# VectorE's chunk work spread over steps, and the DFT steps run in pairs, in a two-layer convolution kernel

## The chip, the cores and the metric

The kernel runs on one NeuronCore of a Trainium2 chip. The metric is the device time of one execution in microseconds (us). The engines are named as the profile names them: PE is TensorE (its weight loads are PEld), DVE is VectorE, ACT is ScalarE, POOL is GpSimd, SP is SyncE, which issues the DMAs.

## The reference

Sixteen images of 32 channels and 96x96 pixels pass through two residual layers.

```python
x = x + L0_conv(gn(x))      # gn: groups of 2 channels, no weights; 9x9 convolution, 32 -> 32
x = x + L1_conv(gn(x))
# L1_conv: 1x1 conv 32 -> 64; rfft2 of every 8x8 patch, * fft1; exact gelu of real and imaginary part;
#          * fft2, irfft2; 7x7 depthwise conv; exact gelu; 1x1 conv 64 -> 32
```

The output is the whole image in fp32, (16, 32, 96, 96).

## The kernel before, in words

**Passes and steps.** The program is a software pipeline over images. Pass `it` runs the 9x9 convolution of image `it` (`conv`), prepares the input of image `it+1` (`prep`), runs the patch transforms of image `it-1` (`spectral`) and the last projection of image `it-2` (`output`). There are 18 passes; all four stages run in passes 2 to 14, pass 15 has no `prep`, pass 16 no `conv` either. A pass is written as STEPS steps, and each engine's program is one hand-written list of the pieces of step 0, step 1, and so on. Engines run their lists in order and meet at semaphores.

**The convolution.** `conv_part` puts the 12 accumulations of an image (`ACCS`; two chunks of six transformed inputs, 27 matmuls each) over the steps by the table `CONV_WEIGHT`. `finished(n)` names the accumulations that end in step n. In every step half of the step's convolution matmuls stand ahead of the step's other PE work and half behind it. An accumulation a is added to the image by DVE (`add_product`, in `x1`), in a single step. Five accumulations ahead, input a+5 is made: DVE normalises a chunk (`normalise`, tile `xn`), DVE and POOL mix rows (`lean` and the four POOL mixes, tile `mix`), POOL or DVE forms `xt` (`transform`), ACT rounds it to `x_hi` (`split_high`) and POOL takes the rest into `x_lo` (`split_low`).

**The patch transforms.** Steps 9 to 17 hold the 1x1 convolution `win` (PE, then DVE adds a bias into `patches`; four PSUM banks in turn). From step 18 on, 16 groups of four channels go through: the DFT on PE into `two_ps` (step 18+m), the scale by fft1 on DVE (tile `yg`), gelu on ACT (`yg`), the product with fft2 on POOL (`yg`, semaphore `weighted`), the inverse DFT on PE into `inv_ps` (step 20+m), copies into `z` by DVE (channels of even number) and ACT (odd), a DMA for the borders, the depthwise convolution on PE (step 25+m) into `dw_ps`, of which there is one, and gelu on ACT into `pix`. PE waits for the second-last ACT result through `gelu2`: a depthwise group can't start before the `pix` of the group ahead of it is read out of `dw_ps`.

**Statistics.** `stats1` in steps 11 to 13 of DVE takes mean and variance of the next image's channels; PE averages them over a group with two small matmuls (`group_mean`, tile `dw_ps<-gn`), the first in step 15. The first convolution of the next image needs the result only in the following pass.

In the two lists that matter, PE's pieces of a step stand as

```python
if conv: conv_part(it, first, lo, mid)      # mid = (lo + hi) // 2
...                                         # projection, win
DFT of group n-18; inverse DFT of group n-20; depthwise group n-25
if conv: conv_part(it, first, mid, hi)
if prep and n == STATS_STEP + 2: group_mean(gn1[:, 0:1], 0, mean1, it + 2, gmean1)
```

Of the kernel before, what the change touches and what calls it, by code (L numbers as in the profile page):

```python
# [99 lines left out]
def build(nc, x, l0_weight, l0_bias, w_in, b_in, fft1, fft2, dw_taps, b_dw, w_out, b_out,  # L100
          c_dft, c_idft, c_ident, c_group, c_grid, out):
    ctx = ExitStack()
    with ctx:
# [121 lines left out]

        def ahead(it, n, conv, prep):

            todo = []
            for a in (finished(n) if conv else ()):
                if a + AHEAD < ACCS:  # L230
                    todo.append((it, a + AHEAD))
                elif prep:
                    todo.append((it + 1, a + AHEAD - ACCS))
            return todo
# [126 lines left out]
        def _(pool):  # L361
# [7 lines left out]

            def transform(i, a):  # L370
# [3 lines left out]
                near, far, even, odd = (mix[:, e] for e in range(4))  # L374
                if j == 0:
                    pool.wait_ge(xn_ready, CHUNKS * i + s + 1)
                    pool.wait_ge(bordered, BORDERS * i + (1 if s == 0 else BORDERS))
                    if s or not isinstance(i, int) or i > 0:
                        pool.wait_ge(xt_dve, DVE_PARTS * (CHUNKS * i + s))
                    pool.tensor_tensor(even, d[4], d[2], ALU.subtract).then_inc(mixed, 1)  # L380
                    pool.tensor_tensor(odd, d[3], d[1], ALU.subtract).then_inc(mixed, 1)
# [618 lines left out]
```

## Time and profile before

| | us |
|---|---|
| three runs: lowest, median, highest | 1971.85, 1973.57, 1974.59 |
| the profiled execution: its own time | 1969.43 |
| its span | 1967.2 |
| PE busy | 1762.6 (90%) |
| DVE busy | 1231.1 (63%) |
| ACT busy | 874.1 (44%) |
| POOL busy | 638.7 (32%) |

The profiled execution is 2.2 us longer than its span, and 4.1 us below the median of the three runs. Busy time counts an engine from an instruction's start to its end; matmuls overlap, so PE at 90% says only how long it was without any. "Granted clock" is the share of full speed that TensorE's clock had.

### The profile page before, as it was taken

How to read it: one execution, taken by the hardware profiler on the slowest of the kernel's cores; microseconds unless marked ns; L12 is line 12 of the kernel's file. 1: busy time of each engine (PE TensorE's matmuls, PEld its weight loads, DVE VectorE, ACT ScalarE, POOL GpSimd, SP SyncE). 2: the span in 40 equal slices, each digit the busy share in tenths (PEclk: the TensorE clock that was granted, in tenths of full speed). 3: DMA queues.
4: the chain of work that ended last, by engine and by line, in shares of the span. 5: the costliest groups of instructions: out<-in, count | busy, mean ns of one | idle time of the engine just before them, and what ended most of it. 6: DMA issues, size and time to landing. Idle time of an engine off the chain costs nothing.

```text
span 1967.2 us, 39601 instructions
## 1 busy us (share of the span) xinstructions
PE 1762.6 (90%) x14208; PEld 1472.1 (75%) x14208; DVE 1231.1 (63%) x2833; ACT 874.1 (44%) x1954; POOL 638.7 (32%) x683
## 2 busy tenths in 40 slices
PE   0398999999898999989999898999989999999997
PEld 0396877878777787877878787787877878788865
DVE  7757567574765757466574756757476574757563
ACT  2214536254352635436264443625535263444555
POOL 2324334152432414234141432414233241433221
PEclk9899999999999999999999999999999999999989
DMA  6121223323223332222324222332322323222232
GB/s 120 24 49 46 59 56 79 67 62 70 57 59 59 81 72 57 64 52 72 61 70 82 49 54 57 77 71 62 67 51 66 61 72 80 52 53 51 66 73 68
DMA packets 219803, 125.30 MB, mean 64 GB/s; under 512 B 118744, under 2 KB 217432, under 8 KB 217432
## 3 DMA queue, kind: packets, MB, share of 16 engines
q1 hardware_dynamic: 219608, 122.76, 28.5%
q8 instruction: 115, 1.88, 0.4%
q14 instruction: 80, 0.66, 0.1%
HBM read 23.59 MB, written 18.87 MB: 22 GB/s over the span
## 4 chain that ended last, share of the span: by engine, by line
PE 46%; issue 21%; POOL 15%; DVE 9%; ACT 5%; DMA 1%; SPq 0%; POOLq 0%; DVEq 0%; ACTq 0%
PE conv_ps L805 19%; POOL yg L412 9%; PE dw_ps L893 8%; PE inv_ps L828 6%; PE two_ps L818 3%; POOL x_lo L396 3%; PE two_ps L855 3%; DVE st L604 2%; PE inv_ps L855 2%; ACT yg L478 2%; PE two_ps L868 2%; ACT z L473 2%; PE inv_ps L878 2%; POOL xt L387 2%; ACT pix L483 1%
## 5 line engine op out<-in xcount | busy, mean ns | idle before, releaser
L805 PE MATMUL conv_ps<-x_hi,taps_lo 128*128 128x288 f32 x1728 | 571.6, 331 | 0.0
L805 PE MATMUL conv_ps<-x_hi,taps_hi 128*128 128x288 f32 x1728 | 542.1, 314 | 21.1 <-DVE taps_lo L763 21.1
L805 PE MATMUL conv_ps<-x_lo,taps_hi 128*128 128x288 f32 x1728 | 549.4, 318 | 0.0
L412 POOL TENSOR_TENSOR yg<-yg,fft_col 80x576 f32<-80x576 f32 x256 | 300.4, 1173 | 553.3 <-ACT yg L478 553.1
L473 ACT ACTIVATE z<-inv_ps 64x288 f32<-64x288 f32 (+2 forms) x768 | 302.8, 394 | 216.5 <-PE inv_ps L878 202.0
L709 DVE COPY z<-inv_ps 64x288 f32<-64x288 f32 (+2 forms) x768 | 331.0, 431 | 82.8 <-PE inv_ps L878 66.6
L805 PEld LDWEIGHTS conv_ps<-x_hi,taps_hi 128*128 128x128 f32 x1728 | 334.5, 194 | 53.6 <-issue 27.2
L805 PEld LDWEIGHTS conv_ps<-x_hi,taps_lo 128*128 128x128 f32 x1728 | 333.3, 193 | 31.4 <-issue 24.2
L805 PEld LDWEIGHTS conv_ps<-x_lo,taps_hi 128*128 128x128 f32 x1728 | 333.8, 193 | 26.4 <-issue 24.5
L699 DVE TENSOR_TENSOR yg<-two_ps,fft_col 80x288 f32<-80x288 f32 x512 | 208.9, 448 | 188.8 <-PE two_ps L868 187.6
L396 POOL TENSOR_TENSOR x_lo<-xt,x_hi 128x288 fp32r<-128x288 f32 x192 | 153.6, 800 | 434.4 <-ACT x_hi L444 434.4
L444 ACT ACTIVATE x_hi<-xt 128x288 fp32r<-128x288 f32 x192 | 85.1, 443 | 392.1 <-POOL xt L387 294.1
L893 PE MATMUL dw_ps<-z,dw 128*64 128x144 f32 x2048 | 222.5, 293 | 27.1 <-ACT pix L483 26.7
L478 ACT ACTIVATE yg<-yg 80x576 f32<-80x576 f32 x256 | 175.2, 684 | 156.8 <-DVE yg L699 151.6
L483 ACT ACTIVATE pix<-dw_ps,bdw_col 128x144 f32<-128x144 f32 x512 | 167.2, 378 | 141.2 <-PE dw_ps L893 134.9
L893 PE MATMUL dw_ps<-zside,dw 96*64 96x144 f32 x2048 | 218.2, 287 | 0.0
L868 PE MATMUL two_ps<-patches,dft 64*80 64x288 f32 x1024 | 185.9, 440 | 32.2 <-DVE yg L699 31.4
L878 PEld LDWEIGHTS inv_ps<-yg,idft 80*64 80x64 f32 x2048 | 115.2, 137 | 102.3 <-issue 94.3
L878 PE MATMUL inv_ps<-yg,idft 80*64 80x144 f32 x2048 | 184.6, 302 | 0.0
L893 PEld LDWEIGHTS dw_ps<-z,dw 128*64 128x64 f32 x2048 | 131.9, 137 | 49.9 <-issue 48.8
L733 DVE SCALAR_TENSOR_TENSOR xb<-inv_ps,bout_col,xb 128x256 f32<-128x256 f32 x144 | 69.6, 483 | 156.5 <-PE inv_ps L828 156.3
L828 PE MATMUL inv_ps<-yg,wout 128*128 128x256 f32 x576 | 149.2, 382 | 0.2 <-ACT yg L451 0.2
(108 smaller groups left out, 1829.0 us busy)
## 6 DMA issues: line engine op xcount, KB each, us to landing
zside<-z SPq DMA_DIRECT2D x768, 78.0 KB, 2.8
x<-in_x_dram SPq DMA_DIRECT2D x64, 288.0 KB, 5.7
xb<-x SPq DMA_DIRECT2D x256, 72.0 KB, 2.1
out_dram<-xb SPq DMA_DIRECT2D x64, 288.0 KB, 4.3
dw<-in_dw_taps_dram SPq DMA_DIRECT2D x4, 1024.0 KB, 15.1
wout<-in_w_out_dram SPq DMA_DIRECT2D x8, 4.0 KB, 1.9
zside<-in_c_grid_dram SPq DMA_DIRECT2D x1, 121.5 KB, 2.2
xb<-in_l_weight_dram SPq DMA_DIRECT2D x4, 12.0 KB, 1.7
```

Of the source, the lines that this page charges most:

```text
L396: pool.tensor_tensor(x_lo[:, a % PARTS, :, PAD9:PAD9 + W], xt[:, a % 2, :, :], x_hi[:, a % PARTS, :, PAD9:PAD9 + W].bitcast(F32), ALU.subt ...
L412: pool.tensor_tensor(spectrum[0:NFR, m % YRING], spectrum[0:NFR, m % YRING], fft2_col[0:NFR, GC * m:GC * (m + 1)].unsqueeze(2).broadcast_t ...
L473: nc.scalar.activation(to, pixels, ACT.Copy).then_inc(z_odd, 1)
L478: nc.scalar.activation(spectrum[0:NFR, m % YRING], spectrum[0:NFR, m % YRING], ACT.Gelu).then_inc(gelu1, 1)
L483: nc.scalar.activation(pix[:, 2 * m + a, :], dw_ps[:, NPATCH * a:NPATCH * (a + 1)], ACT.Gelu, bias=bdw_col[:, 2 * m + a:2 * m + a + 1]).th ...
L699: v.tensor_tensor(spectrum[0:NFR, m % YRING].rearrange("f c (n p) -> f p c n", p=2)[:, p], two_ps[p][0:NFR, 0:GC * NPOS].rearrange("f (c n ...
L709: v.tensor_copy(to, pixels).then_inc(z_even, 1)
L805: done = mm(conv_ps[a % CONV_BANKS][:, 0:CN], taps[:, j, dx, :], data[:, j, :, dx:dx + W], start=(i == 0), stop=(i == MACS - 1))
L828: done = mm(inv_ps[u % 2][:, 0:UQ * PX], wout[:, c].rearrange("p q o -> p (q o)"), turned[:, u % 2, :, PX * c:PX * (c + 1)].rearrange("p e ...
L868: done = mm(two_ps[p][0:NFR, 0:GC * NPOS], dft[PX * p:PX * (p + 1), 0:NFR], data, start=True, stop=True)
L878: done = mm(inv_ps[m % 2][PX * c:PX * (c + 1), NPATCH * a:NPATCH * (a + 1)], idft[0:NFR, :], spectrum[0:NFR, m % YRING, 2 * a + c, :], sta ...
L893: done = mm(dw_ps[PX * c:PX * (c + 1), NPATCH * a:NPATCH * (a + 1)], dw[0:rows, ch, side, :], data.rearrange("p (r c) -> p r c", c=ZW)[:, ...
```

## The change

- `add_product` takes a half: the first half of an accumulation's additions stays in the step in which it ends, the second moves to the next step. `normalise` stays in that step, behind the additions; `lean` moves one step later, and the POOL mixes of `xn` (now `mix_inner`) stand two steps later. `transform`, `split_high` and `split_low` of input a+5 move one step later, and three steps for the first input of a chunk (`SPLIT`).
- The two group means of the statistics move from steps 15 and 18 to steps 17 and 19, with what follows them on DVE.
- On PE, steps 18 to 33 are run in pairs: all convolution matmuls of an even step stand ahead of the pair's other work and all of the odd step's behind it; between them DFT, inverse, inverse, depthwise, DFT, depthwise. On DVE the scale stands ahead of the copies to `z` in even steps and behind them in odd ones; on ACT the gelu of `dw_ps` stands ahead of that of `yg`.
- The depthwise groups start one step earlier (24), and a pass has 40 steps instead of 41.
- At the start, SP's load of image 1 waits for the Gaussian table alone and no longer for all six tap tables.

```diff
-STEPS = 41
-WIN_STEP, DFT_STEP, IDFT_STEP, DW_STEP = 9, 18, 20, 25
+STEPS = 40
+WIN_STEP, DFT_STEP, IDFT_STEP, DW_STEP = 9, 18, 20, 24
...
+FINISH = {a: n for n in range(STEPS) for a in finished(n)}
+SPLIT = []
+for _a in range(ACCS):
+    SPLIT.append(min(STEPS - 1, max([FINISH[_a] + (1 if (_a + AHEAD) % PARTS else 3), *SPLIT[-1:]])))
...
-            sp.wait_ge(taps_ready, PARTS)
+            sp.wait_ge(gauss_ready, 1)
...
+                    for i, s in new_chunks(it, n - 2, conv, prep):
+                        mix_inner(i, s)
                     for i, a in ahead(it, n, conv, prep):
                         transform(i, a)
                         split_low(i, a)
...
+                    if n % 2:
+                        to_z(last, n, spectral)
+                    scale_spectrum(last, n, spectral)
+                    if n % 2 == 0:
+                        to_z(last, n, spectral)
...
+                    for a in (finished(n - 1) if conv and n else ()):
+                        add_product(it, parity, a, 1)
                     for i, a in ahead(it, n, conv, prep):
-                        if a % PARTS == 0:
-                            normalise(i, parity if i is it else 1 - parity, a // PARTS)
-                            lean(i, a // PARTS)
                         if a % PARTS >= POOL_PARTS:
                             transform(i, a)
+                    for i, s in new_chunks(it, n - 1, conv, prep):
+                        lean(i, s)
                     for a in (finished(n) if conv else ()):
-                        add_product(it, parity, a)
+                        add_product(it, parity, a, 0)
+                    for i, s in new_chunks(it, n, conv, prep):
+                        normalise(i, parity if i is it else 1 - parity, s)
...
-                    mid = (lo + hi) // 2
+                    paired = DFT_STEP <= n < DFT_STEP + GROUPS
+                    mid = (lo + hi) // 2 if not paired else lo if n % 2 else hi
...
+                    if spectral and paired and n % 2 == 0:
+                        forward(last, n)
+                        inverse(last, n)
+                        inverse(last, n + 1)
+                        depthwise(last, n)
+                        forward(last, n + 1)
+                        depthwise(last, n + 1)
+                    if spectral and not paired:
+                        inverse(last, n)
+                        depthwise(last, n)
...
-                    if prep and n == STATS_STEP + 2:
+                    if prep and n == STATS_STEP + 4:
                         group_mean(gn1[:, 0:1], 0, mean1, it + 2, gmean1)
-                    if prep and n == STATS_STEP + 5:
+                    if prep and n == STATS_STEP + 6:
                         group_mean(gn1[:, 4:5], 1, var1, it + 2, gvar1)
```

**DVE in pass 2, steps 12 and 13, up to the mean for which PE waits.** Before (L604 takes the statistics of the next image, L613 to L616 are `normalise`, L630 `lean`, L658 and L659 the two halves of `add_product`, L689 the bias of `win`, L583 the mean):

```order
L604 BN_STATS st<-x 128x6 x2
L613 COPY xn<-xn 128x96 [waits mixed]
L615 MEMSET xn 128x96 [waits bordered]
L616 TENSOR_SCALAR xn<-x,gn 128x1152
L630 SCALAR_TENSOR_TENSOR mix<-xn 128x288 [waits xt_dve,xn_ready]
L630 SCALAR_TENSOR_TENSOR mix<-xn 128x288
L658 TENSOR_TENSOR x<-x,conv_ps 128x6x96 [waits x1_ready,conv_done]
L659 TENSOR_TENSOR x<-x,conv_ps 128x6x96
L689 TENSOR_TENSOR patches<-two_ps,bin_row 128x256x2 [waits win_done]
L604 BN_STATS st<-x 128x6 x2
L582 MEMSET gn 128x1 [waits bn1]
L583 BN_AGGR gn<-st 128x2
```

Now (L621 the statistics, L630 to L633 `normalise`, L677 the halves of `add_product`, L647 `lean`, L731 the bias, L600 the mean):

```order
L630 COPY xn<-xn 128x96 [waits mixed]
L632 MEMSET xn 128x96 [waits bordered]
L633 TENSOR_SCALAR xn<-x,gn 128x1152
L731 TENSOR_TENSOR patches<-inv_ps,bin_row 128x256x2 [waits win_done]
L621 BN_STATS st<-x 128x6 x2
L677 TENSOR_TENSOR x<-x,conv_ps 128x6x96
L647 SCALAR_TENSOR_TENSOR mix<-xn 128x288 [waits xt_dve,xn_ready]
L647 SCALAR_TENSOR_TENSOR mix<-xn 128x288
L731 TENSOR_TENSOR patches<-two_ps,bin_row 128x256x2 [waits win_done]
L621 BN_STATS st<-x 128x6 x2
L599 MEMSET gn 128x1 [waits bn1]
L600 BN_AGGR gn<-st 128x2
```

The same instructions stand between the same two ends; `normalise` and one half of the addition have moved ahead of a bias, and `lean` behind the other half.

**PE in a middle pass, a step with all three transforms (before) and a pair of them (now), up to the first convolution matmul behind.** Before (L868 DFT, L878 inverse, L893 depthwise, L805 convolution):

```order
L868 MATMUL two_ps<-patches,dft 80x288 x2
L878 MATMUL inv_ps<-yg,idft 64x144 x4
L893 MATMUL dw_ps<-z,dw 64x144 x2
L893 MATMUL dw_ps<-zside,dw 64x144 x2
L893 MATMUL dw_ps<-z,dw 64x144 x2
L893 MATMUL dw_ps<-zside,dw 64x144 x2
L805 MATMUL conv_ps<-x_lo,taps_hi 128x288
```

Now (L878 DFT, L891 inverse, L909 depthwise, L838 convolution):

```order
L878 MATMUL two_ps<-patches,dft 80x288 x2
L891 MATMUL inv_ps<-yg,idft 64x144 x8
L909 MATMUL dw_ps<-z,dw 64x144 x2
L909 MATMUL dw_ps<-zside,dw 64x144 x2
L909 MATMUL dw_ps<-z,dw 64x144 x2
L909 MATMUL dw_ps<-zside,dw 64x144 x2
L878 MATMUL two_ps<-patches,dft 80x288 x2
L909 MATMUL dw_ps<-z,dw 64x144 x2
L909 MATMUL dw_ps<-zside,dw 64x144 x2
L909 MATMUL dw_ps<-z,dw 64x144 x2
L909 MATMUL dw_ps<-zside,dw 64x144 x2
L838 MATMUL conv_ps<-x_hi,taps_lo 128x288
```

Two depthwise groups that had some ten convolution matmuls, a DFT and an inverse between them now have one DFT.

**ACT in pass 2, where the first inputs of the next image are rounded: step 29 before, step 32 now.** Before (L478 gelu of `yg`, L483 gelu of `dw_ps`, L444 `split_high`, L473 the copies to `z`):

```order
L478 ACTIVATE yg<-yg 80x576 [waits scaled]
L483 ACTIVATE pix<-dw_ps,bdw_col 128x144 [waits dw_done]
L483 ACTIVATE pix<-dw_ps,bdw_col 128x144
L444 ACTIVATE x_hi<-xt 128x3x96 [waits conv_done,xt_pool]
L473 ACTIVATE z<-inv_ps 64x2x12x12 [waits dw_done,idft_done]
L473 ACTIVATE z<-inv_ps 24x2x11x12
L473 ACTIVATE z<-inv_ps 32x2x11x12
```

Now (L495 gelu of `dw_ps`, L501 gelu of `yg`, L461 `split_high`, L490 the copies to `z`):

```order
L495 ACTIVATE pix<-dw_ps,bdw_col 128x144 [waits dw_done]
L495 ACTIVATE pix<-dw_ps,bdw_col 128x144
L501 ACTIVATE yg<-yg 80x576 [waits scaled]
L461 ACTIVATE x_hi<-xt 128x3x96 [waits conv_done,xt_pool] x2
L490 ACTIVATE z<-inv_ps 64x2x12x12 [waits dw_done,idft_done]
L490 ACTIVATE z<-inv_ps 24x2x11x12
L490 ACTIVATE z<-inv_ps 32x2x11x12
```

The roundings of the first two inputs of the next image, three steps apart before (steps 29 and 32), stand together in step 32, and both wait for POOL.

## Rows read from the trace of the kernel before

**Rows 1.** Stretches: us, busy time (instructions) by engine, granted clock, DMA share, GB/s.

```profile
1205.47:1321.67 116.20, 108.90 (x888) 91.01 (x889) 73.42 (x174) 53.33 (x120) 39.24 (x42) 0.98 0.29 65
1205.40:1208.80 3.40, 3.33 (x11) 2.98 (x12) 1.70 (x4) 0.00 (x0) 0.00 (x0) 0.50 0.00 0
```

**Rows 2.** PE in order of time, pass 10: start, length, [idle before <- releaser].

```profile
1205.47 0.59 PE L785 MATMUL dw_ps<-gn,group 128*128 128x1 f32 x2 [3.71 <-DVE gn L583]
...
1225.24 0.71 PE L868 MATMUL two_ps<-patches,dft 64*80 64x288 f32 x4 [1.32 <-DVE yg L699]
...
1258.59 0.72 PE L868 MATMUL two_ps<-patches,dft 64*80 64x288 f32 x4 [0.80 <-DVE yg L699]
...
1261.12 0.47 PE L893 MATMUL dw_ps<-z,dw 128*64 128x144 f32 x4 [1.17 <-ACT pix L483]
```

**Rows 3.** DVE in order of time, steps 11 to 13 of that pass.

```profile
1197.18 1.01 DVE L604 BATCH_NORM_STATS2 st<-x 128x6 f32<-128x384 f32 x2
...
1200.78 1.43 DVE L630 SCALAR_TENSOR_TENSOR mix<-xn 128x288 f32<-128x288 f32 x2
...
1203.45 0.68 DVE L689 TENSOR_TENSOR patches<-two_ps,bin_row 128x512 f32<-128x512 f32 x1
...
1205.10 0.31 DVE L583 BATCH_NORM_AGGREGATE gn<-st 128x2 f32<-128x36 f32 x1
```

**Rows 4.** The line of `lean`: shortest, median, longest instruction in ns.

```profile
L630 DVE SCALAR_TENSOR_TENSOR mix<-xn x64: 457/1048/1322, 49.5 to 1787.1; 128x288 f32<-128x288 f32 x64
```

**Rows 5.** PE in order of time: step 27 of pass 9; step 15 of pass 10.

```profile
1124.84 0.72 PE L868 MATMUL two_ps<-patches,dft 64*80 64x288 f32 x4
1125.48 0.71 PE L878 MATMUL inv_ps<-yg,idft 80*64 80x144 f32 x8
1126.02 0.42 PE L893 MATMUL dw_ps<-z,dw 128*64 128x144 f32 x4
...
1127.12 0.40 PE L805 MATMUL conv_ps<-x_lo,taps_hi 128*128 128x288 f32 x1
...
1128.67 0.71 PE L868 MATMUL two_ps<-patches,dft 64*80 64x288 f32 x4
...
1200.59 1.03 PE L855 MATMUL inv_ps<-win,zside 128*128 128x256 f32 x4
```

**Rows 6.** The chain that ended last: one unbroken stretch of convolution matmuls.

```profile
96.76 32.69 PE conv_ps L805 x239
```

**Rows 7.** ACT in order of time: the second rounding; three pieces of step 27.

```profile
54.47 0.44 ACT L444 ACTIVATE x_hi<-xt 128x288 fp32r<-128x288 f32 x1 [1.65 <-POOL xt L387]
...
1126.24 1.23 ACT L473 ACTIVATE z<-inv_ps 64x288 f32<-64x288 f32 x3 [1.20 <-PE inv_ps L878]
1127.49 0.68 ACT L478 ACTIVATE yg<-yg 80x576 f32<-80x576 f32 x1
1128.20 0.65 ACT L483 ACTIVATE pix<-dw_ps,bdw_col 128x144 f32<-128x144 f32 x2
```

**Rows 8.** POOL in order of time: the first transform at the start, a weighting later.

```profile
51.55 0.79 POOL L387 TENSOR_TENSOR xt<-mix 128x288 f32<-128x288 f32 x1
...
1151.04 1.15 POOL L412 TENSOR_TENSOR yg<-yg,fft_col 80x576 f32<-80x576 f32 x1 [4.58 <-ACT yg L478]
```

**Rows 9.** PE in order of time: the first mean of pass 0, then pass 16.

```profile
90.97 0.58 PE L785 MATMUL dw_ps<-gn,group 128*128 128x1 f32 x2 [12.01 <-DVE gn L583]
...
1891.70 0.72 PE L868 MATMUL two_ps<-patches,dft 64*80 64x288 f32 x4 [0.92 <-DVE yg L699]
...
1923.40 0.47 PE L893 MATMUL dw_ps<-z,dw 128*64 128x144 f32 x4 [0.16 <-ACT pix L483]
...
1928.71 0.47 PE L893 MATMUL dw_ps<-z,dw 128*64 128x144 f32 x4 [0.16 <-ACT pix L483]
...
1939.53 0.47 PE L893 MATMUL dw_ps<-z,dw 128*64 128x144 f32 x4 [0.83 <-ACT pix L483]
...
1941.57 0.47 PE L893 MATMUL dw_ps<-z,dw 128*64 128x144 f32 x4 [0.83 <-ACT pix L483]
```

More of the change, by code:

```diff
@@ L224, in in_slot, with target, new_chunks @@
             return len(range(j % ZPAIRS, GROUPS // 2, ZPAIRS)) * last + j // ZPAIRS + 1
+        def target(it, a, prep):
+            if a + AHEAD < ACCS:
+                return [(it, a + AHEAD)]
+            return [(it + 1, a + AHEAD - ACCS)] if prep else []
         def ahead(it, n, conv, prep):
[L228 to L234, printed above, removed]
+            return [t for a in range(ACCS) if conv and SPLIT[a] == n for t in target(it, a, prep)]
+        def new_chunks(it, n, conv, prep):
+            return [(i, t // PARTS) for a in range(ACCS) if conv and FINISH[a] == n for i, t in target(it, a, prep) if t % PARTS == 0]
         block = ctx.enter_context(nc.Block())
@@ L373, in transform @@
                 d = input_blocks()
[L374 to L381, printed above, removed]
+                near, far = (mix[:, e] for e in range(2))
                 if j < POOL_PARTS:
@@ L422, in _ @@
             inverse_std(gn1, veps1, rstd1, 0)
+            mix_inner(0, 0)
             for a in range(AHEAD):
@@ L649, in add_product @@
                 halves = mine.rearrange("p (k e o) w -> p o k e w", e=2, o=2)
-                if j:
+                if j and half == 0:
                     dve.wait_ge(x1_ready, added(it, a - 1))
                 if j == 0:
-                    for e in range(M4):
+                    for e in (2 * half, 2 * half + 1):
                         v.scalar_tensor_tensor(every[:, :, e], product, l0_bias_col[:, :], every[:, :, e],
@@ L712, in one_pass @@
                         stats1(it + 1, 1 - parity, range(first, first + 2))
-                    if prep and n == STATS_STEP + 3:
+                    if prep and n == STATS_STEP + 5:
                         group_var(gn1, 0, it + 1, gmean1, diff1, var1)
@@ L832, in project, with forward @@
                 done.then_inc(out_done, 1)
+            def forward(last, n):
+                m = n - DFT_STEP
+                if 0 <= m < GROUPS:
+                    if m == 0:
+                        pe.wait_ge(win_ready, NWIN * (last + 1))
+                    else:
+                        pe.wait_ge(scaled, 2 * GROUPS * last + 2 * m)
+                    for p in range(2):
+                        data = patches[PX * p:PX * (p + 1), GC * m:GC * (m + 1), :]
+                        done = mm(two_ps[p][0:NFR, 0:GC * NPOS], dft[PX * p:PX * (p + 1), 0:NFR], data, start=True, stop=True)
+                    done.then_inc(dft_done, 1)
@@ new lines, in inverse @@
+            def inverse(last, n):
+                m = n - IDFT_STEP
+                if 0 <= m < GROUPS:
+                    pe.wait_ge(weighted, GROUPS * last + m + 1)
+                    if m >= 2:
+                        pe.wait_ge(z_even, HALO * (GROUPS * last + m - 1))
+                        pe.wait_ge(z_odd, HALO * (GROUPS * last + m - 1))
+                    for a in range(2):
+                        for c in range(2):
+                            done = mm(inv_ps[m % 2][PX * c:PX * (c + 1), NPATCH * a:NPATCH * (a + 1)],
+                                      idft[0:NFR, :], spectrum[0:NFR, m % YRING, 2 * a + c, :],
+                                      start=True, stop=True)
+                    done.then_inc(idft_done, 1)
@@ new lines, in depthwise @@
+            def depthwise(last, n):
+                m = n - DW_STEP
+                if 0 <= m < GROUPS:
+                    pe.wait_ge(side_ready[m // 2 % ZPAIRS], SIDES * in_slot(last, m))
+                    if m >= 1:
+                        pe.wait_ge(gelu2, 2 * GROUPS * last + 2 * m)
+                    for a in range(2):
+                        for side in range(2):
+                            for c in range(2):
+                                ch, slot = GC * m + 2 * a + c, m % ZRING
+                                rows = SIDE if side else P
+                                data = zside[0:SIDE, slot, a, c, :] if side else z[:, slot, a, c, 1:1 + PR * ZW]
+                                done = mm(dw_ps[PX * c:PX * (c + 1), NPATCH * a:NPATCH * (a + 1)], dw[0:rows, ch, side, :],
+                                          data.rearrange("p (r c) -> p r c", c=ZW)[:, :, 0:PC],
+                                          start=(side == 0), stop=(side == 1))
+                    done.then_inc(dw_done, 1)
@@ L858, in one_pass @@
                         done.then_inc(win_done, 1)
-                    m = n - DFT_STEP
-                    if spectral and 0 <= m < GROUPS:
-                        if m == 0:
-                            pe.wait_ge(win_ready, NWIN * it)
-                        else:
-                            pe.wait_ge(scaled, 2 * GROUPS * last + 2 * m)
-                        for p in range(2):
-                            data = patches[PX * p:PX * (p + 1), GC * m:GC * (m + 1), :]
-                            done = mm(two_ps[p][0:NFR, 0:GC * NPOS], dft[PX * p:PX * (p + 1), 0:NFR], data, start=True, stop=True)
-                        done.then_inc(dft_done, 1)
```

100 lines of the change are left out of this document (43 added, 57 removed).

## The prediction

> **What bounds the kernel now.** I read the stretches first, then PE in order of time, then the engines that PE waits for. From one group mean to the next a pass takes 116.20 us and PE is busy for 108.90 of them [rows 1], so PE sets the time, and there are two ways to shorten a pass: 7.30 us of PE's idle time, and the PE work itself. The idle time is in four places, the same in every pass from 2 to 14 [rows 2]: 3.71 us at the group mean of step 15, which waits for DVE; 1.32 and 0.80 at a DFT that waits for DVE's scale; 1.17 at a depthwise group that waits for ACT's `pix`; the rest is small. There are 14 passes with such a mean. Behind the 3.71 us the granted clock is 0.50 for 3.4 us, the lower level of 1.2 GHz, while the mean over the pass is 0.98, which leaves room for one such stretch [rows 1]: the shorter waits of this pass were not followed by one. A stretch at half clock holds back at most 1.7 us of PE work.
>
> **The wait at the mean.** DVE is late because steps 11 to 13 hold its statistics, `normalise`, `lean` and an addition: the run begins at 1197.18 and its last instruction ends at 1205.41 [rows 3]. The new order leaves the same instructions there, so the run is nearly as long. But `lean` gets shorter: its two instructions took 1.43 us here [rows 3], one alone 0.457, the median 1.048 [rows 4]. POOL's mixes of the same tile start when `xn` is there, and now an addition, statistics and a bias lie between `xn` and `lean`, as long as the mixes: I take two at 0.46, 0.9 us, a gain of 0.5. So DVE is ready at about 1204.9. PE came to the mean at 1205.47 - 3.71 = 1201.76, 1.2 us after that step's `win` began at 1200.59 [rows 5]; two more steps of that length carry it to 1204.2. On the way step 17's `win` needs the bias of step 13, which started 1.65 us before the mean's instruction [rows 3] and so ends at 1203.6: PE stops 0.6 us in all instead of 3.71. Bounds: 0, and 1.1 if `lean` stays at 1.43. Gain 3.1 per pass.
>
> A rule bears on this. The Trainium skill ("SBUF — State Buffer", "SBUF: two separate sides") says that a VectorE instruction with two SBUF inputs and a GpSimd instruction that reads SBUF take a shared pair of ports in turn, and the later one waits for the whole of the other. The two levels of [rows 4] agree with it. Without it 1.43 would stay, and the sum below would be 7 us smaller (14 passes by 0.5).
>
> **PE's work.** In step 27 the DFT takes 0.64 to the next kind, the inverse 0.54, the depthwise group 1.10, and ten convolution matmuls 1.55, 3.83 us in all [rows 5]. In an unbroken stretch a convolution matmul takes 32.69/239 = 0.137 us [rows 6], so ten would take 1.37: going into and out of the convolution costs 0.18 each time. Steps 18 to 40 do that 23 times in a pass, the new order 14 times (8 pairs and steps 34 to 39). Nine fewer are 1.6 us; an inverse behind an inverse or ahead of a depthwise group takes 0.54, one ahead of the convolution a tenth more (estimate from the differences in [rows 5]), which adds some 0.4 over the pairs: 2.0 us per pass, 15 passes. Bounds: 0, if one kind behind another costs as much as convolution does, and 2.7 (0.3 each).
>
> **New waits in the pairs.** Put a pair's first DFT at 0. The inverses start at 0.64 and 1.18, the depthwise group at 1.72, the second DFT at 2.82, and PE is ready for the second depthwise group at 3.46. That one must wait until ACT has emptied the only `dw_ps`: where nothing else holds PE, depthwise to depthwise takes 1941.57 - 1939.53 = 2.04 us [rows 9]. So it starts at 3.76: 0.30 us idle in each of five pairs (24 to 32), 1.5 per pass, where ten convolution matmuls hid it before. A pair then takes 3.76 + 1.10 + 20 matmuls (2.92) = 7.78 us, against 7.66 for two steps. Step 19's DFT has nothing ahead of it but step 18's, and waits for the scale as in pass 16, 0.92 us [rows 9]. In pairs 20 to 24 the second inverse waits for a weighting whose DFT came late in the pair ahead; I take 0.4, between 0 and the 1.32 that such a chain cost [rows 2]. The border DMAs have four steps instead of five before their depthwise group; I cost that at nothing, since two pairs lie between, over 12 us, and if that cover were gone, the first depthwise group of a pair would wait. What 1.32, 0.80 and 1.17 were is gone: additions are halved, and `lean` and the mixes stand apart.
>
> **Where that stall goes: step 32.** ACT now rounds two inputs of the next image there, and each waits for a POOL transform; the second transform stands behind the first `x_lo`. On ACT, `z`, `pix` and gelu of step 33 are queued behind them, and PE's depthwise group of step 34 waits for that `pix`. With pair 32 at 0: `pix` of step 32 ends at about 3.6, gelu takes 0.68 [rows 7], POOL's weighting 1.15 [rows 8], to 5.5. From the first transform's start to the end of the second rounding took 54.91 - 51.55 = 3.36 us at the start of the program [rows 7, 8]: 8.9. Then `z` 1.23 and `pix` 0.65 [rows 7], with gaps to 11.0. PE is there at 3.76 + 1.10 + 16 matmuls (2.4) + inverse 0.54 = 7.8. So it idles 3.2 us, in 14 passes. Bounds: 0, and 4.5 if POOL is slower by a weighting. Since this is close to the 3.71 that was followed by the low clock, and the other waits are close to those that were not, I leave the number of low stretches as it is.
>
> **Start and end.** The first mean of pass 0 waits 12.01 us [rows 9], for a load that now is issued earlier. What stays is DVE's run of steps 11 to 13, 8 us long [rows 3]; I take 4.5 as gained (0 to 12). Pass 16 has no convolution. There two steps take 1928.71 - 1923.40 = 5.31 us [rows 9]. In a pair the second inverse waits for the second DFT of the pair ahead, through ACT: from one second inverse, depthwise 0.54, `pix` out after 2.43, gelu 3.1, `z` 4.35, `pix` 5.0, gelu 5.7, weighting 6.9, next at 7.1. That is 1.8 more in five pairs, 9 us lost (bounds: 0, and 14 if the three pairs without depthwise lose as much).
>
> **The sum.** Idle per pass: 7.30 goes, 0.6 + 0.92 + 0.4 + 1.5 + 3.2 = 6.6 comes, 0.7 less. With 2.0 of work, 2.7 by 14 passes is 37.8. Pass 15 has no preparation and few waits now: the new ones, 2.8, less 2.0, cost 0.8. Then -37.8 + 0.8 - 4.5 + 9 = -32.5. The profiled execution took 1969.4 us, 2.2 outside its span; it becomes 1937. The median of the runs lies 4.1 higher, 1973.6: I predict 1941.
>
> **Rivals.** *The clock stays up.* If 3.2 us at step 34 is not enough for a low stretch, 14 by 1.7 = 24 us more are gained: 1917. For it: 1.32 was not followed by one. Against: 3.2 is nearer to 3.71.
> *Nothing is gained in PE's work.* If DFT behind depthwise costs what convolution behind depthwise does, the 2.0 fall away, 30 us, and the waits have only changed places: 1971, no change. For it: the trace never shows the two side by side in a loaded pass.
> *Slower: the pairs run at the pace of ACT and POOL.* The loop worked out for pass 16 is 7.1 us, the loaded pair 7.78: 0.7 us of room. DVE's additions, the roundings and the mixes stand in that loop too. If they make it 0.8 us longer than PE's pair, seven pairs in 15 passes lose 84 us: 2025; from 0.3 us on (32 us) it decides the sign. For it: a single late scale already cost 1.32. Against: in odd steps the chunk work stands behind the scale, and ACT's own work in a pair is 2 by (1.23 + 0.65 + 0.68) and one rounding of 0.44 [rows 7], 5.6 us.
>
> **Chances.** My forecast, 1925 to 1960: 0.58. Clock up: 0.15. No change: 0.15, of which 0.05 still ends faster and 0.03 slower. Slower: 0.12. Faster by over 0.2%, about what a measurement of this kernel can tell from no change: 0.58 + 0.15 + 0.05 = 0.78; within it 0.07; slower 0.15. The range, 1910 to 1975, takes in the clock and the bound of PE's work, and leaves out the slower rival and part of the first.
>
> **What the new profile would show.** PE before the mean, now step 17: under 1.1 us, else the DVE part is wrong. `lean` at 0.46 each. PE before the second depthwise group of a pair 0.3 (`pix`), before the DFT of step 19 0.9, before the depthwise group of step 34 about 3 with POOL's `xt` ahead of ACT. PE's busy time down by some 30 us. In pass 16 pairs 7 us apart. I am wrong if the second inverse of the loaded pairs waits for POOL, or if step 34 runs through.

## The result, and the profile after

| kernel | us, median | ratio to before, 95% interval | from image to image, passes 2 to 14, us |
|---|---|---|---|
| before | 1974.08 | | 117.13 |
| changed | 1939.41 (lowest 1938.24, highest 1940.33) | 0.9826 [0.9809, 0.9843] | 114.21 |

The change gains 1.7%, 35 us; 1941 was forecast. The last column is the mean time from one mean of the second layer's statistics on VectorE to the next (L583 before, L600 after). The two profiled executions, 1969.43 and 1938.95 us, lie 30.5 us apart: passes 1 to 14 gain 39.7 us and the start 7.1; pass 15 gives 0.8 back and the end 15.4.

Two middle passes and the stretch behind the longest wait of the second, as [rows 1] show them of before (columns as there):

```profile
1174.67:1289.63 114.96, 108.86 (x891) 92.38 (x889) 71.65 (x173) 52.21 (x120) 38.83 (x42) 0.97 0.30 66
1289.63:1403.08 113.45, 107.43 (x891) 91.08 (x889) 71.71 (x173) 52.30 (x120) 38.83 (x42) 0.98 0.30 66
1355.90:1359.30 3.40, 3.40 (x19) 3.02 (x15) 0.82 (x2) 1.49 (x5) 0.85 (x1) 0.50 0.38 95
```

In the second, at the same granted clock of 0.98 as before, PE's busy time fell from 108.90 to 107.43 us and its idle time from 7.30 to 6.02. PE in order of time in such a pass shows where the idle time is now; of the five waits of 0.19 or 0.20 for `pix` one is shown:

```profile
1288.81 1.10 PE L936 MATMUL two_ps<-win,zside 128*128 128x256 f32 x4 [0.28 <-DVE patches L731]
1294.23 0.71 PE L878 MATMUL two_ps<-patches,dft 64*80 64x288 f32 x4 [0.92 <-DVE yg L700]
...
1308.47 0.71 PE L878 MATMUL two_ps<-patches,dft 64*80 64x288 f32 x4 [0.33 <-DVE yg L700]
1314.30 0.71 PE L891 MATMUL inv_ps<-yg,idft 80*64 80x144 f32 x8 [0.23 <-POOL yg L426]
1316.84 0.47 PE L909 MATMUL dw_ps<-z,dw 128*64 128x144 f32 x4 [0.20 <-ACT pix L495]
...
1355.11 0.47 PE L909 MATMUL dw_ps<-z,dw 128*64 128x144 f32 x4 [3.00 <-ACT pix L495]
```

Nothing waits for the mean in these passes any more. In place of the 3.71 us of [rows 2] there are 0.28 in step 17; the 3.00 at step 34 are a new wait, and the stretch at half clock that stood behind the mean (0.50 in the second row of [rows 1]) stands behind step 34 (0.50 again, above). DVE's run of steps 11 to 13, which answers to [rows 3], and the line of `lean`, which answers to [rows 4]:

```profile
1282.44 1.01 DVE L621 BATCH_NORM_STATS2 st<-x 128x6 f32<-128x384 f32 x2
...
1287.25 0.82 DVE L647 SCALAR_TENSOR_TENSOR mix<-xn 128x288 f32<-128x288 f32 x2
...
1289.63 0.31 DVE L600 BATCH_NORM_AGGREGATE gn<-st 128x2 f32<-128x36 f32 x1
```

```profile
L647 DVE SCALAR_TENSOR_TENSOR mix<-xn x64: 445/451/1052, 49.1 to 1741.8; 128x288 f32<-128x288 f32 x64
```

The run takes 7.5 us instead of 8.2; 0.61 of the difference is the two `lean`, 0.82 instead of 1.43. Step 32 on ACT, then on POOL:

```profile
1347.09 0.65 ACT L495 ACTIVATE pix<-dw_ps,bdw_col 128x144 f32<-128x144 f32 x2 [0.25 <-PE dw_ps L909]
...
1350.42 0.45 ACT L461 ACTIVATE x_hi<-xt 128x288 fp32r<-128x288 f32 x1 [2.10 <-POOL xt L401]
1352.60 0.44 ACT L461 ACTIVATE x_hi<-xt 128x288 fp32r<-128x288 f32 x1 [1.73 <-POOL xt L401]
1353.06 1.23 ACT L490 ACTIVATE z<-inv_ps 64x288 f32<-64x288 f32 x3
1354.31 0.65 ACT L495 ACTIVATE pix<-dw_ps,bdw_col 128x144 f32<-128x144 f32 x2
```

```profile
1348.39 1.14 POOL L426 TENSOR_TENSOR yg<-yg,fft_col 80x576 f32<-80x576 f32 x1 [1.94 <-ACT yg L501]
1349.49 0.81 POOL L401 TENSOR_TENSOR xt<-mix 128x288 f32<-128x288 f32 x1
1350.94 0.80 POOL L410 TENSOR_TENSOR x_lo<-xt,x_hi 128x288 fp32r<-128x288 f32 x1 [0.64 <-ACT x_hi L461]
1351.69 0.79 POOL L401 TENSOR_TENSOR xt<-mix 128x288 f32<-128x288 f32 x1
```

ACT sits idle 2.10 and 1.73 us for POOL with `z` and the next `pix` queued behind, and that `pix` ends at 1354.96, just ahead of the depthwise group at 1355.11. The end, from the last mean of the second layer's statistics on, changed and before:

```profile
1824.08:1936.70 112.62, 86.72 (x622) 64.59 (x620) 49.31 (x114) 51.14 (x115) 18.85 (x17) 0.80 0.25 61
```

```profile
1870.02:1967.20 97.18, 79.09 (x622) 58.05 (x620) 48.86 (x114) 52.34 (x115) 18.85 (x17) 0.89 0.29 71
```

The same 622 PE instructions took 7.6 us longer at a clock of 0.80 instead of 0.89, and PE was idle 25.9 us instead of 18.1, 7.8 more.

### The profile page after: what moved, and what is told of

Same layout as the page of the kernel before. It is cut to its first block, busy times and chain, and to the rows that moved or that the text cites. A ratio compares the mean times of both kernels' runs of the same rounds, so it can differ in the third digit from the quotient of the medians.

```text
span 1936.7 us, 39602 instructions
## 1 busy us (share of the span) xinstructions
PE 1744.9 (90%) x14208; PEld 1477.0 (76%) x14208; DVE 1205.8 (62%) x2833; ACT 856.8 (44%) x1954; POOL 631.9 (33%) x683
## 4 chain that ended last, share of the span: by engine, by line
PE 38%; issue 27%; POOL 17%; DVE 11%; ACT 3%; DMA 2%; SPq 1%; POOLq 1%; DVEq 0%; ACTq 0%
PE conv_ps L838 16%; POOL yg L426 9%; PE dw_ps L909 6%; PE inv_ps L861 6%; POOL x_lo L410 4%; PE two_ps L851 3%; PE two_ps L936 2%; DVE st L621 2%; POOL xt L401 2%; PE inv_ps L891 1%; DVE yg L700 1%; PE two_ps L878 1%; DVE x L677 1%; SPq L347 1%; DMA zside<-z 1%
## 5 line engine op out<-in xcount | busy, mean ns | idle before, releaser
L838 PE MATMUL conv_ps<-x_lo,taps_hi 128*128 128x288 f32 x1728 | 573.8, 332 | 0.0
L838 PE MATMUL conv_ps<-x_hi,taps_hi 128*128 128x288 f32 x1728 | 538.2, 311 | 21.1 <-DVE taps_lo L796 21.1
L838 PE MATMUL conv_ps<-x_hi,taps_lo 128*128 128x288 f32 x1728 | 535.8, 310 | 0.0
L426 POOL TENSOR_TENSOR yg<-yg,fft_col 80x576 f32<-80x576 f32 x256 | 305.6, 1194 | 547.2 <-ACT yg L501 547.2
L490 ACT ACTIVATE z<-inv_ps 64x288 f32<-64x288 f32 (+2 forms) x768 | 302.4, 394 | 216.5 <-PE inv_ps L891 200.4
L838 PEld LDWEIGHTS conv_ps<-x_hi,taps_hi 128*128 128x128 f32 x1728 | 334.9, 194 | 31.6 <-DVE taps_lo L796 21.2
L838 PEld LDWEIGHTS conv_ps<-x_lo,taps_hi 128*128 128x128 f32 x1728 | 334.6, 194 | 30.7 <-issue 24.2
L838 PEld LDWEIGHTS conv_ps<-x_hi,taps_lo 128*128 128x128 f32 x1728 | 334.6, 194 | 26.0 <-issue 20.7
L909 PE MATMUL dw_ps<-z,dw 128*64 128x144 f32 x2048 | 234.1, 303 | 63.2 <-ACT pix L495 58.5
L461 ACT ACTIVATE x_hi<-xt 128x288 fp32r<-128x288 f32 x192 | 84.5, 441 | 379.7 <-POOL xt L401 272.8
L501 ACT ACTIVATE yg<-yg 80x576 f32<-80x576 f32 x256 | 174.2, 680 | 151.1 <-DVE yg L700 150.3
L495 ACT ACTIVATE pix<-dw_ps,bdw_col 128x144 f32<-128x144 f32 x512 | 167.2, 378 | 149.0 <-PE dw_ps L909 146.2
L909 PE MATMUL dw_ps<-zside,dw 96*64 96x144 f32 x2048 | 229.5, 296 | 0.0
L909 PEld LDWEIGHTS dw_ps<-z,dw 128*64 128x64 f32 x2048 | 136.9, 141 | 117.0 <-issue 110.4
L878 PE MATMUL two_ps<-patches,dft 64*80 64x288 f32 x1024 | 187.2, 443 | 24.3 <-DVE yg L700 23.5
L891 PE MATMUL inv_ps<-yg,idft 80*64 80x144 f32 x2048 | 170.4, 302 | 11.6 <-POOL yg L426 10.2
L891 PEld LDWEIGHTS inv_ps<-yg,idft 80*64 80x64 f32 x2048 | 121.5, 140 | 75.7 <-issue 41.3
```

The source lines that it names most:

```text
L426: pool.tensor_tensor(spectrum[0:NFR, m % YRING], spectrum[0:NFR, m % YRING], fft2_col[0:NFR, GC * m:GC * (m + 1)].unsqueeze(2).broadcast_t ...
L490: nc.scalar.activation(to, pixels, ACT.Copy).then_inc(z_odd, 1)
L495: nc.scalar.activation(pix[:, 2 * m + a, :], dw_ps[:, NPATCH * a:NPATCH * (a + 1)], ACT.Gelu, bias=bdw_col[:, 2 * m + a:2 * m + a + 1]).th ...
L501: nc.scalar.activation(spectrum[0:NFR, m % YRING], spectrum[0:NFR, m % YRING], ACT.Gelu).then_inc(gelu1, 1)
L838: done = mm(conv_ps[a % CONV_BANKS][:, 0:CN], taps[:, j, dx, :], data[:, j, :, dx:dx + W], start=(i == 0), stop=(i == MACS - 1))
L878: done = mm(two_ps[p][0:NFR, 0:GC * NPOS], dft[PX * p:PX * (p + 1), 0:NFR], data, start=True, stop=True)
```

## The experiments

Every edit is to the changed kernel unless it says otherwise. The kernel before, run beside each group of them, had medians of 1965.6 to 1977.0 us, so the ratios compare best.

| run | us, median | ratio to before, 95% interval | image to image, us |
|---|---|---|---|
| second rounding later | 1879.15 | 0.9505 [0.9486, 0.9524] | 110.02 |
| both roundings later | 1865.48 | 0.9441 [0.9425, 0.9457] | 108.91 |
| spread alone | 1855.51 | 0.9391 [0.9374, 0.9409] | 109.37 |
| pairs alone (on before) | 2041.68 | 1.0334 [1.0317, 1.0352] | 120.76 |
| end in single steps | 1925.84 | 0.9754 [0.9732, 0.9775] | 113.94 |
| first load late | 1942.98 | 0.9826 [0.9807, 0.9845] | 114.36 |
| means alone (on before) | 1908.65 | 0.9660 [0.9641, 0.9679] | 112.76 |
| lean beside the mixes | 1941.36 | 0.9830 [0.9812, 0.9848] | 114.48 |
| late and end single | 1856.33 | 0.9427 [0.9382, 0.9472] | 109.03 |
| spread, step 18 | 1841.07 | 0.9343 [0.9297, 0.9389] | 108.27 |
| single, 40 steps | 1894.37 | 0.9614 [0.9568, 0.9660] | 111.87 |
| reordered pairs | 1822.56 | 0.9215 [0.9189, 0.9240] | 106.84 |

**Step 32.** The theory is the chain on ACT and POOL above; it is cut in two doses.

```diff
+SPLIT[8] = 34
```

```diff
+SPLIT[7], SPLIT[8], SPLIT[9] = 34, 35, 36
```

> The changed kernel with one thing moved: the second input of the next image is made and rounded in step 34 instead of step 32, so that step 32 holds one rounding. Theory (the 3.0 us before the depthwise group of step 34 is ACT queued behind the second of two roundings): the chain shrinks by one x_lo, one xt and one x_hi, some 2.0 us, so that wait falls to about 1.0 us, 14 passes by 2.0 = 28 us less, 1911 us. If the low clock behind the wait goes as well, up to 57 us less, 1882. Rival (the wait only stands where the pass has slack, and PE would meet it elsewhere): 1939 us, as the changed kernel.

> The changed kernel with the first, second and third input of the next image made in steps 34, 35 and 36 instead of 32, 32 and 35, behind the last weighting on POOL and the last gelu of yg on ACT. Theory: nothing on ACT is then queued ahead of the pix of step 33 but z, and the 3.0 us at step 34 go in 14 passes, 42 us: 1897 us if the low-clock stretches stay (at another wait), and about 1868 if they go too, since a stretch costs some 1.5 us of a pass and there are 19 of them by length. Rival 1: the wait moves to the first depthwise groups of the next steps, which now follow roundings: within 10 us of 1939. Rival 2: the inputs come too late for the start of the next pass, where PE waits for x_lo: above 1939.

The waits of PE for `pix` in the whole run (us in total, times, longest), first the changed kernel, then the two:

```profile
PE dw_ps L909 <- ACT pix L495: 58.5, 93, 3.0
```

```profile
PE dw_ps L911 <- ACT pix L497: 28.7, 94, 0.8
```

```profile
PE dw_ps L911 <- ACT pix L497: 17.7, 80, 0.8
```

Passes 1 to 14 as a whole (columns as in [rows 1]), the changed kernel and then with one rounding moved:

```profile
124.42:1717.08 1592.66, 1501.72 (x12363) 1272.21 (x12363) 999.32 (x2414) 728.05 (x1673) 543.35 (x588) 0.98 0.30 65
```

```profile
124.55:1660.77 1536.22, 1474.90 (x12363) 1248.50 (x12363) 999.27 (x2414) 728.28 (x1673) 543.83 (x588) 1.00 0.31 68
```

With one rounding moved the longest wait is 0.8 us, the wait time falls by 29.8, and the span by 57.0. The other 27 us are the clock: the same 12363 PE instructions are busy for 26.8 us less, since the 65 us at half clock behind step 34 are gone; of passes 1 to 14 only the 6.8 at the start of pass 1 stay. With both moved another 13.7 us go. Both came within 3 us of what the theory gave with the clock; all its rivals fail.

**Which half of the change gains.** Spread alone has one step at a time on PE, DVE and ACT, and 41 steps (only the table and PE's line are shown); pairs alone is the kernel before with the paired lists.

```diff
-DW_STEP, STEPS = 24, 40
+DW_STEP, STEPS = 25, 41
-paired = DFT_STEP <= n < DFT_STEP + GROUPS
+paired = False
```

> The changed kernel without the pairs: 41 steps, the depthwise groups from step 25, convolution half ahead and half behind in every step, DVE's scale always ahead of its copies, ACT's gelu of yg ahead of that of pix. VectorE's spread work, the later means and the earlier load stay. Theory (the gain comes from the mean's wait and the low clock behind it, the pairs give back about what they save): the 3.71 us at the mean and the stretch behind it go, 14 by 3.4 + 1.5, and 7 us at the start: about 1898 us, and down to 1860 if the halved additions also clear the waits of 1.32, 0.80 and 1.17 us. Rival (the pairs carry the gain, by nine fewer ways into and out of the convolution and the better order): between 1945 and 1974.

> The kernel before with the pairs alone: 40 steps, the depthwise groups from step 24, the paired order on PE, DVE and ACT; additions whole, lean behind normalise, the means in steps 15 and 18, the first load late. Theory (pairs give back what they save): PE's work falls by some 1.2 us a pass, waits of 0.9, 0.6 and five by 0.2 us come, the mean's 3.71 stay, the end loses 15 us: 1960 to 2005. Rival (the pairs carry the gain): 1950 or less.

The spread work alone gains 119 us, 4 more than the theory's 1860 allowed, and adding the pairs to it costs 84 of them; on the kernel before they cost 67, beyond the 2005 that the theory allowed. In pairs alone, PE in order of time:

```profile
1239.69 0.59 PE L796 MATMUL dw_ps<-gn,group 128*128 128x1 f32 x2 [3.60 <-DVE gn L583]
...
1262.94 0.71 PE L856 MATMUL two_ps<-patches,dft 64*80 64x288 f32 x4 [3.06 <-DVE yg L682]
...
1301.03 0.47 PE L887 MATMUL dw_ps<-z,dw 128*64 128x144 f32 x4 [1.40 <-ACT pix L478]
```

The 3.06 us are the 1.32 of [rows 2], grown. DVE shows why, first in the kernel before, then in pairs alone:

```profile
1222.18 0.16 DVE L598 SCALAR_TENSOR_TENSOR gn<-gn 128x1 f32<-128x1 f32 x1 [2.06 <-POOL gn L401]
```

```profile
1258.47 0.16 DVE L598 SCALAR_TENSOR_TENSOR gn<-gn 128x1 f32<-128x1 f32 x1 [2.06 <-POOL gn L401]
...
1259.22 1.54 DVE L662 SCALAR_TENSOR_TENSOR x<-conv_ps,x 128x288 f32<-128x288 f32 x4
1260.68 1.35 DVE L695 COPY z<-inv_ps 64x288 f32<-64x288 f32 x3
1262.06 0.82 DVE L682 TENSOR_TENSOR yg<-two_ps,fft_col 80x288 f32<-80x288 f32 x2
```

In step 20 DVE sits 2.06 us in front of the norm, for POOL's inverse root, in both. Behind it stand an undivided addition and the scale, and in pairs alone the copies (1.35 us) come in between. In the changed kernel the norm stands a step later and the addition is halved. In passes 1 to 14 PE is idle for 46 us more than before, and 160 us instead of 78 are at half clock; the end loses 14.6. So the pairs need the spread work. The slow rival of the prediction foresaw a loss of this size, 84 us, but from seven pairs in every pass; here it is mainly this one wait in each pass and the low clock behind it.

**The place of the means.** Additions whole, no pairs, on the kernel before:

```diff
-if prep and n == STATS_STEP + 2: group_mean(gn1[:, 0:1], ...)
+if prep and n == STATS_STEP + 4: group_mean(gn1[:, 0:1], ...)
-if prep and n == STATS_STEP + 5: group_mean(gn1[:, 4:5], ...)
+if prep and n == STATS_STEP + 6: group_mean(gn1[:, 4:5], ...)
-if prep and n == STATS_STEP + 3: group_var(gn1, ...)
+if prep and n == STATS_STEP + 5: group_var(gn1, ...)
-if prep and n == STATS_STEP + 7: group_norm(gn1, ...)
+if prep and n == STATS_STEP + 8: group_norm(gn1, ...)
```

> The kernel before with one thing changed: the two group means on PE stand in steps 17 and 19 instead of 15 and 18, with the pieces of VectorE that need them two steps and one step later. Additions stay whole, lean stays behind normalise, no pairs. Theory (the later place alone covers most of VectorE's run): the 3.71 us fall to about 1.2, 14 by 2.5 = 35 us less, 1939 us; and if the low-clock stretch behind them goes too, some 1.5 to 2 us a pass more, 1911 to 1918 us. The rest of what the spread work gave (1856 us without pairs) would then be the halved additions, by the waits of 1.32, 0.80 and 1.17 us. Rival (the order of VectorE's pieces decides, and the place of the mean little): 1960 us or more.

```profile
1216.95 0.71 PE L869 MATMUL two_ps<-patches,dft 64*80 64x288 f32 x4 [0.80 <-DVE yg L699]
1219.48 0.47 PE L894 MATMUL dw_ps<-z,dw 128*64 128x144 f32 x4 [1.17 <-ACT pix L483]
...
1278.83 1.10 PE L856 MATMUL two_ps<-win,zside 128*128 128x256 f32 x4 [1.12 <-DVE patches L689]
1282.36 0.72 PE L869 MATMUL two_ps<-patches,dft 64*80 64x288 f32 x4 [0.75 <-DVE patches L689]
```

The rows are PE in order of time, over one turn of the pass. The means' place alone is worth 66 us, nearly twice the whole change; the time is 2 us below the 1911 to 1918 expected with the low stretch gone, though 8 of 14 passes still have one, behind the waits of 0.80 and 1.17. The 3.71 us became 1.12 and 0.75, and the 1.32 of [rows 2] is gone with additions still whole: it came with the norm that waited for POOL (the 2.06 us above). The 0.80 and 1.17 stay; in spread alone neither is left, so these are most of what the divided work takes away, with the low clock behind them: 53 us lie between the two kernels, 4 of them the load's (below).

**`lean` and POOL.**

```diff
-for i, s in new_chunks(it, n - 1, conv, prep): lean(i, s)
     for i, s in new_chunks(it, n, conv, prep):
         normalise(...)
+        lean(i, s)
```

> The changed kernel with lean back directly behind normalise, where POOL's mixes of the same tile run at the same time; the additions stay in halves. Theory (lean at 0.45 us is short because POOL has left xn by then): the two instructions take 1.05 to 1.3 us where they stand beside a mix, some 1.0 us more in all for VectorE's run of steps 11 to 13, and PE's wait in step 17 grows from 0.28 to between 0.8 and 1.3 us: 7 to 14 us more, 1946 to 1953. Rival (lean's length does not depend on where it stands): 0.45 us each as now, and 1939 us.

DVE, POOL and PE of this kernel in order of time:

```profile
1288.88 1.43 DVE L647 SCALAR_TENSOR_TENSOR mix<-xn 128x288 f32<-128x288 f32 x2
...
1289.09 0.90 POOL L388 TENSOR_TENSOR mix<-xn 128x288 f32<-128x288 f32 x1 [12.05 <-DVE xn L633]
1289.96 1.01 POOL L389 TENSOR_TENSOR mix<-xn 128x288 f32<-128x288 f32 x1
...
1293.24 1.10 PE L935 MATMUL two_ps<-win,zside 128*128 128x256 f32 x4 [0.68 <-DVE patches L731]
```

Beside the mixes the two `lean` take 1.43 us again and the mixes 0.90 and 1.01, against 0.80 alone: its length does depend on its neighbour, and the rival falls. The wait in step 17 grew from 0.28 to 0.68, less than the 0.8 expected, and 0.40 in 14 passes is 5.6 us. The time itself, +2 us with overlapping intervals, tells nothing apart; in the traces PE is idle for 6.0 us more in passes 1 to 14, and busy for 3.0 less, with 55 us at half clock instead of 72. The Trainium skill ("SBUF — State Buffer", "SBUF: two separate sides") says that VectorE with two SBUF inputs and GpSimd take a shared port pair in turn, where GpSimd reads SBUF too; these rows agree, as both got longer.

**The start and the end.** One line of SP, and the paired lists left out where a pass has no convolution (PE's line is shown; the order on DVE and ACT follows it):

```diff
-sp.wait_ge(gauss_ready, 1)
+sp.wait_ge(taps_ready, PARTS)
```

```diff
-paired = DFT_STEP <= n < DFT_STEP + GROUPS
+paired = DFT_STEP <= n < DFT_STEP + GROUPS and conv
```

> The changed kernel with the load of image 1 again behind all six tap tables. Theory (the start gained 7.1 us because the statistics of image 1 in pass 0 waited for that load): 7 us more, 1946 us, with a wait of some 12 us again before the first mean of pass 0. Rival (the load was hidden, and the start gained from VectorE's shorter run in steps 11 to 13): 1939 us.

> The changed kernel with pass 16, the one with transforms and no convolution, in the old order of single steps on PE, DVE and ACT; the other passes in pairs. Theory (the end lost time because in a pair a second inverse waits for a whole loop over DVE, ACT and POOL, and no convolution covers it): the 15.4 us that the end lost come back, but for some 2 us of the earlier depthwise groups: 1924 to 1927 us. Rival (the end is longer because the clock is low there, whatever the order of the work): 1939 us, and as many us at low clock.

The first mean of pass 0, in the changed kernel and with the load late:

```profile
85.57 0.59 PE L818 MATMUL dw_ps<-gn,group 128*128 128x1 f32 x2 [5.54 <-DVE gn L600]
```

```profile
89.89 0.58 PE L818 MATMUL dw_ps<-gn,group 128*128 128x1 f32 x2 [9.32 <-DVE gn L600]
```

The load moves the mean by 4.3 us. The times differ by 3.6 us, too little for their intervals. So neither text was right: the load is 4.3 of the 7.1. Of the other 2.8 the later means bring 1.8, as the start of means alone shows (129.7 us to the first mean of the second layer's statistics, 131.5 before); what brings the last 1.0 was not tried apart. The end in single steps gives 13.6 us, as expected:

```profile
1820.98:1921.50 100.52, 82.01 (x622) 60.07 (x620) 48.83 (x114) 52.34 (x115) 18.86 (x17) 0.84 0.28 68
```

12.1 of the 15.4 us come back: 7.4 in idle time (18.5 instead of 25.9) and 4.7 in PE's busy time, as the clock rises from 0.80 to 0.84. Its rival was half right: the low clock is a part of the loss, but most of it follows the order of the work.

**Single steps with 40 steps.** `paired = False` alone, so that both roundings stay in step 32:

> The changed kernel in single steps, but with its 40 steps and the depthwise groups from step 24, so that both roundings still stand in step 32. It tells whether the 3.0 us at step 34 come from the two roundings in one step alone or need the pairs too. Theory (the pairs bring the depthwise groups of steps 32 and 33 close together, so ACT has less room; single steps hide part): the wait before the depthwise group of step 34 is 1.0 to 1.5 us, and the time 1875 to 1895 us. Rival 1 (the roundings alone do it): 3.0 us stay, 1920 us or more. Rival 2 (the pairs alone do it): no wait there, 1856 us.

```profile
1218.72 0.47 PE L906 MATMUL dw_ps<-z,dw 128*64 128x144 f32 x4 [2.31 <-ACT pix L500]
```

2.31 of the 3.00 us (PE in order of time) are there without pairs. The time fits the theory, the wait doesn't: the roundings do most of it, the pairs 0.7. Of the 84 us that the pairs cost, some 40 came with the shorter table that puts both roundings into one step, and some 45 with the pairs themselves, about 12 of these at the end.

**Are pairs worth anything?** First both cures together; then spread alone with one line changed; then that kernel with pairs that begin in odd steps, in another order, with ACT's `pix` ahead of `z` in the first step of a pair and the roundings in steps 35 to 37.

> The changed kernel with both cures: the first three inputs of the next image in steps 34, 35 and 36, and pass 16 in single steps. Theory (the two losses of the pairs are separate, one in passes 1 to 14, one at the end): the gains add, 1939 - 74 - 14 = about 1852 us, level with the spread work without pairs (1855.5). Rival (both gains come through the same shortage of clock and overlap): 1860 to 1866.

```diff
-mid = (lo + hi) // 2
+mid = hi if n == DFT_STEP else (lo + hi) // 2
```

> The spread work without pairs (41 steps), and in step 18 all of the step's convolution ahead of the DFT instead of half of it. Theory (the 1.46 us before the DFT of step 18 is idle time because only half the step's convolution stands between the last win and the DFT that needs its bias): eight more matmuls at 0.137 us cover 1.1 us of it in 15 passes, 16 us less than 1855.5: 1839 us. Rival (the scale and what follows it then come later and PE waits for them in step 19): 1855 us.

```diff
+paired = conv and 25 <= n < 35
 forward(last, n)
+depthwise(last, n)
 inverse(last, n)
 inverse(last, n + 1)
-depthwise(last, n)
 forward(last, n + 1)
 depthwise(last, n + 1)
```

> The best kernel so far (spread work in single steps, 41 steps, step 18's convolution first, 1841 us) with pairs where they should pay: steps 25 to 34 of the passes that have convolution. In a pair the first depthwise group stands ahead of both inverses, so that 1.08 us more lie between it and the second one; ACT takes its pix first. The first three inputs of the next image are made in steps 35 to 37. Theory (pairs save about 0.19 us for each way out of the convolution that they spare, and what they lost was in their waits, which this order takes away): five fewer in 15 passes, 14 us less, 1827 us, with no wait for pix before a pair's second depthwise group. Rival (a pair always pays with new waits, for the scale, the weighting or the border DMA, what it saves): 1841 us or more.

The matching pass of the three, each at full clock:

```profile
1236.13:1344.91 108.78, 105.76 (x891) 89.82 (x889) 72.11 (x173) 51.98 (x120) 39.03 (x42) 1.00 0.32 69
```

```profile
1226.58:1334.83 108.25, 107.25 (x890) 89.79 (x889) 73.32 (x173) 53.25 (x120) 38.02 (x43) 1.00 0.31 70
```

```profile
1212.47:1319.27 106.80, 106.02 (x890) 89.64 (x889) 72.99 (x173) 52.74 (x120) 39.48 (x43) 1.00 0.32 70
```

The time of both cures, 1856 us, lies between the theory's 1852 and the rival's 1860, too close to either for its interval. The traces tell them apart: passes 1 to 14 take 1519.6 us, against 1518.2 with both roundings later, and the end 100.1, against 100.5 with the end in single steps. The two gains add. The convolution ahead of step 18's DFT took that wait from 1.46 to 0.39, and the time from 1855.5 to 1841, where 1839 was expected. Against that kernel (the pairs, too, have all of step 18's convolution ahead of its DFT) the pairs of the change spare PE 1.49 us of work (105.76 against 107.25) and bring 2.02 us more idle time (3.02 against 1.00): they lose. Five pairs in the new order keep 1.23 us of the work saved and have 0.78 us idle; no wait before a second depthwise group is left. That gave 18.5 us where 14 were expected; the later roundings were not tried apart, but in passes 1 to 14 PE's busy time fell by 18.4 us and its idle time by 1.8, so nearly all of it is PE's work. At 1822.56 us this is the fastest kernel, 7.9% under before.

## Why the prediction was right, and where it was not

- **The mean.** Right: 0.28 us of stop where 0.6 was forecast, with `lean` at 0.45. For `lean` at 1.43 the bound was 1.1: the stop was 0.68 with `lean` beside the mixes, and 1.12 in means alone.
- **The waits of 1.32, 0.80 and 1.17.** Gone, as forecast; but the reason given, halved additions and parted `lean`, is wrong for 1.32, which was the norm waiting for POOL.
- **PE's work.** 2.0 us a pass forecast, 1.5 measured, at 0.98 and again at full clock. PE's busy time fell by 18 us, not 30; the end's slow matmuls hide 7.6 of what the passes saved.
- **New waits.** 0.92 as forecast; the scale and weighting of the early pairs 0.33 + 0.23 for 0.4; `pix` five times 0.20 for 0.30; step 34 3.00 for 3.2, by the chain that was written down. The border DMAs, costed at nothing, held PE 4.4 us in 7 waits, 2.7 of them in two waits at the end, where no convolution covers them.
- **The clock.** Low stretches were to stay as many. 13 of the 14 waits at step 34 were followed by one, and passes 1 to 14 have 72 us at half clock against 78. The rival that priced their end at 24 us put the size right: 27 in the first experiment. But one stretch a pass was read from pass 10 alone, with the shorter waits as harmless. In the kernel before, 4 of the 14 passes have another stretch, behind the waits of 0.80 and 1.17.
- **Passes 2 to 14.** 2.92 us each, for 2.7. In the passes set side by side above, the work fell by 0.5 less than forecast and the idle time by 0.6 more (1.28 for 0.7), so the two misses cancel. Pass 15 lost 0.84, for 0.8.
- **The rivals.** PE's work did shrink. The clock did not stay up. The loaded pairs did not run at the pace of ACT and POOL: apart from step 19's 0.92, their waits for a scale or a weighting are 0.34 us at most in passes 2 to 14.
- **The start.** 4.5 forecast for the load, 4.3 measured; 7.1 in all.
- **The step that failed is the end: "9 us lost (bounds: 0, and 14 …)".** It measured 15.4, outside its bounds. The idle time is about as worked out, 7.8 us, with 6.9 in waits of inverses for POOL; the pairs are 6.7 to 7.6 us apart where 7.1 was worked out. Missing is PE's own work, 7.6 us longer, with 44.9 us of that stretch at half clock instead of 21.1; in single steps 4.7 of the 7.6 come back. The total came out within 2 us by luck: the start gave 2.6 us and passes 1 to 14 1.9 us more than forecast.
- **A larger piece of luck is in the parts.** By the prediction's own terms the spread work gains 98 us (6.7 by 14 and 4.5) and the pairs cost 66 (84 of new waits in 14 passes, 2.8 in pass 15 and 9 at the end, less 30 of work). Measured are 119 and 84. Each is off by some 20 us, and the two cancel in the sum. The largest term left out is the low clock: 72 us at half clock went with the spread work and 65 came back with the pairs.

## What to carry to other kernels

Follow a forecast wait back to the instruction that causes it before you accept it as the price of an edit: two roundings in one step cost 60 us and were one table entry. Price an edit made of several parts part by part, since one part (the place of two small matmuls) can be worth nearly twice the whole. When two pieces of one engine are put together to save the way in and out, look at what has one buffer between them, and put other work there.

## What the runs showed of the hardware

- Waits of 2.85 to 3.00 us came with a stretch at 0.50 (1.2 GHz), which began between 1.0 us before their end and 0.9 us behind it, in 13 of 14 passes (changed kernel); waits of 2.15 to 2.31 us in 11 of 14 (single, 40 steps); 1.46 us in none of passes 2 to 14 (spread alone). But two waits close together, 0.80 and 1.17 us with 1.36 us of work between them, were followed by one in 8 of 14 passes (means alone) and in 4 of 14 in the kernel before.
- Of the two passes of the changed kernel shown first, the one with 6.8 us at half clock took 1.5 us longer than the one with 3.4 (114.96 against 113.45): a low stretch costs less than half of its length. In means alone a pass with one of 3.4 us took 113.05 us and one with none 111.52, 1.5 again. The Trainium skill ("TensorE: Matmul & The Clock Gate", "Terms") takes the penalty as about half of the time at the lower clock; the estimate by that would be 1.7.
- Another kind of PE work between convolution matmuls costs time even without a wait: sparing nine ways into and out of the convolution saved 1.49 us of PE's busy time a pass, five of them 1.23, that is 0.17 and 0.25 each. How much of it is the shorter inverse inside a pair was not measured apart.
